# Second convolution: down products five pairs behind the up products instead of eight, the router's transposes and their copy one pair later

**Profiler page.** One profiled execution on the slowest core, in us unless ns is written; L12 is line 12 of the kernel. 1 busy time (PEld: TensorE's weight loads), 2 busy tenths in 40 slices (PEclk: granted clock), 3 DMA queues, 4 the chain that ended last, 5 costly groups with the idle time before them and its releaser, 6 DMA issues. The chain is left out here.

```text
span 1641.1 us, 31607 instructions
## 1 busy us (share of the span) xinstructions
PE 1191.2 (73%) x6568; PEld 951.6 (58%) x6569; DVE 1034.7 (63%) x3853; ACT 648.2 (39%) x1259; POOL 712.4 (43%) x680
## 2 busy tenths in 40 slices
PE   4799922433208999999937989889797099999930
PEld 4799922322207999999924545455454077777730
DVE  7677714755614666666647576767756478888854
ACT  4333303544303444444433465555645134444410
POOL 0100003777772444444444067374645545555520
PEclk9899965555558999999967999999998589999975
DMA  5033288422212222222242022021101122222249
GB/s 210 11 104 109 89 94 271 115 70 58 59 35 59 62 62 63 62 62 63 62 138 67 1 56 62 18 67 40 32 24 35 45 76 78 78 78 75 82 116 261
DMA packets 139200, 129.26 MB, mean 79 GB/s; under 512 B 56292, under 2 KB 119013, under 8 KB 138215
## 3 DMA queue, kind: packets, MB, share of 16 engines
q1 hardware_dynamic: 89396, 79.76, 18.2%
q0 software_dynamic: 19968, 39.44, 7.4%
q10 hardware_dynamic: 29778, 9.45, 2.9%
HBM read 78.66 MB, written 50.99 MB: 79 GB/s over the span
## 5 line engine op out<-in xcount | busy, mean ns | idle before, releaser
L626 POOL DMA_INDIRECT routed<-r_xn,r_slot x320 | 341.6, 1068 | 261.1 <-DVEq L615 147.6
L855 POOL DMA_INDIRECT answers<-e_y,e_dest x304 | 291.0, 957 | 334.4 <-ACT e_y L954 263.3
L1004 DVE COPY e_ht<-e_ps_ht 128x512 f32<-128x512 f32 (+1 forms) x304 | 169.6, 558 | 170.0 <-PE e_ps_ht L891 163.6
L899 PE MATMUL e_ps_y<-w,e_ht 128*128 x1824 | 257.8, 278 | 12.8 <-DVE e_ht L1004 12.8
L899 PEld LDWEIGHTS e_ps_y<-w,e_ht 128*128 128x128 f32 x1824 | 228.3, 192 | 18.3 <-issue 16.9
L1170 PE MATMUL c_pz<-c_c,down 116*120 116x512 f32 (+1 forms) x392 | 193.3, 609 | 0.0
L954 ACT ACTIVATE e_y<-e_ps_y,e_weight 128x128 f32<-128x128 f32 x304 | 111.7, 368 | 202.6 <-PE e_ps_y L899 201.9
L874 PE MATMUL e_ps_x<-ident,e_xg 128*128 128x128 f32 x310 | 86.2, 278 | 96.5 <-DMA e_xg<-routed 96.5
L891 PE MATMUL e_ps_ht<-ident,e_h 128*128 128x128 f32 x912 | 150.5, 274 | 1.2 <-DVE e_h L990 1.2
L881 PE MATMUL e_ps_h<-w1h,e_xl 128*128 x308 | 150.7, 489 | 0.4 <-issue 0.3
L1144 PE MATMUL c_py<-c_xh,gl 121*116 121x512 f32 (+1 forms) x196 | 119.3, 609 | 38.8 <-DVE c_xl L1254 36.6
(11 more groups left out here) (140 smaller groups left out, 2396.0 us busy)
## 6 DMA issues: line engine op xcount, KB each, us to landing
e_xg<-routed SPq DMA_DIRECT2D x318, 66.0 KB, 1.8
answers<-answers SPq DMA_DIRECT2D x32, 480.0 KB, 8.6
c_w<-in_w SPq DMA_DIRECT2D x32, 448.0 KB, 3.4
c_x<-in_xh SPq DMA_DIRECT2D x4, 1536.0 KB, 8.2
routed<-r_xn,r_slot POOLq DMA_INDIRECT x320, 2.4
answers<-e_y,e_dest POOLq DMA_INDIRECT x304
x<-x SPq DMA_DIRECT2D x96, 48.0 KB
w1l<-in_w SPq DMA_DIRECT2D x2, 2048.0 KB, 11.9
```

Source lines behind the costliest of these rows:

```text
L626: ro.nc.gpsimd.indirect_dma_start(ro.xs, bass.IndirectOffsetOnAxis(ap=ro.slot[0:px, q, c:c + 1], axis=0), ro.xn[0:px, q, k, t, :], None).t ...
L855: nc.gpsimd.indirect_dma_start(ys, bass.IndirectOffsetOnAxis(ap=dest[:, s:s + 1], axis=0), y[:, s, :], None).then_inc(stored[s], 16)
L899: ins = nc.tensor.matmul(ps_y[s % 2][:, 0:P], ht[:, s % 2, c * P:(c + 1) * P], wt.w2[:, bass.ds(w + c * P, P)], start=c == 0, stop=c == ch ...
L1004: nc.vector.tensor_copy(ht[:, s % 2, :], ps_ht[s % 2][:, 0:HID]).then_inc(ht_ready, 1)
```

**Timings so far.**

| what | value |
| --- | --- |
| median of three executions | 1640.59 us (1636.65 to 1641.65) |
| the profiled execution, its own time | 1642.87 us |
| its span | 1641.1 us |
| TensorE (PE) busy, share of the span | 1191.2 us, 73% |
| VectorE (DVE) busy | 1034.7 us, 63% |
| GpSimd (POOL) busy | 712.4 us, 43% |
| ScalarE (ACT) busy | 648.2 us, 39% |
| first up product to last up product of the second convolution | 856.5 to 1240.4 us of the span |
| its last scatter starts | 1297.35 us |
| first matmul of the experts behind it | 1309.47 us |

**Computes.**

```python
def _L1_conv_ref(x, bias, up_filter, down_filter):      # x: [16, 128, 24, 24]
    y = _upfirdn2d_sep(x, up_filter, UP, 1, PADDING, float(UP * UP))   # zero-insert by 2, 12 taps
    y = y + bias[None, :, None, None]
    y = jnp.where(y >= 0, y, y * SLOPE) * GAIN
    y = jnp.clip(y, -CLAMP, CLAMP)
    y = _upfirdn2d_sep(y, down_filter, 1, DOWN, (0, 0, 0, 0), 1.0)     # 12 taps, keep every second
    return y

def _L1_ffn_ref(hidden_states, router_w, w1, w2, w3):
    router_logits = x @ router_w
    probs = jax.nn.softmax(router_logits, axis=-1)
    routing_weights, selected_experts = jax.lax.top_k(probs, TOP_K)    # 2 of 8
    ...
    return out

x = x + _L1_conv_ref(_ln_c(x), ...)
t = _to_tokens(x)
t = t + _L1_ffn_ref(_ln_t(t), ...)
```

**Modification.**

`LAG` goes from 8 to 5, so the down products of a pair, and with them `DOWN` and every step counted from it, come three steps earlier. The transposes of a routed tile go from `after(4)` to `after(5)` and their copy by ScalarE from `after(5)` to `after(6)`; the logits stay at `after(7)`.

```diff
@@ -1068,7 +1068,7 @@
         AHEAD = 7
-        LAG = 8
+        LAG = 5
         up_w = lambda m: slice(m * PPX, (m + 1) * PPX)
         last_pair = lambda q: min(ROWS * q + 2 * ROWS - 1, PAIRS - 1)
 
@@ -1180,7 +1180,7 @@
                     route_ranks(ro, pe, ig, q)
                 for ig, p in pair(it, n - LAG):
                     down(ig, p)
-                for ig, q in due(it, n, after(4)):
+                for ig, q in due(it, n, after(5)):
                     route_turn(ro, pe, ig, q)
             pe.wait_ge(bias_split, 1)
             turns(pe, step)
@@ -1224,7 +1224,7 @@
                     norm_root(ro.norm, act, ig, q)
                 for ig, q in due(it, n, after(4)):
                     route_copy_rows(ro, act, ig, q)
-                for ig, q in due(it, n, after(5)):
+                for ig, q in due(it, n, after(6)):
                     route_copy_turned(ro, act, ig, q)
                 for ig, q in due(it, n, SCALE):
                     normalise(ig, q)
```

**Forecast.** It took TensorE, mainly its wait before the transposes, to bound the steady part and GpSimd's scatters the end: 1640.6 - 15 - 4 = 1621.6 us. It predicted 1622 us, between 1607 and 1636 us.

**Effect.** Change in run time: +2.2%.

The changed kernel took 1674.87 us in the median (1669.60 to 1678.89), the kernel before 1639.91 us (1636.35 to 1641.65) beside it: ratio 1.0217, 95% interval 1.0200 to 1.0235. It is 35 us slower. The profiled execution took 1677.29 us, its span is 1675.5 us.

A forecast was written before the change was run, and what follows sets the result against it.

The forecast's parts named there:

- TensorE, as the busiest engine, decides the time of the stage: Steady part of the second convolution: TensorE busiest, 86.40 and 90.93 us of each 100, against VectorE's 70.08 and 64.96.
- the new phase of the router can only help: Routing's phase against the convolution's own norm moves, counted within the gain of some 15 us; no separate size given.
- some 15 of the 25.4 us before the transposes come back: TensorE's wait before the router's transposes: one more step, about 3.3 us, wins some 15 us; the rest becomes later waits.
- ScalarE no longer has both normalisations in one step: On ScalarE, the moved routing phase separates the router's normalisation from the convolution's; no size of its own.
- the last group's slots come some 10 us earlier, a net gain of about 4 us at the end: Behind the last up product: GpSimd's scatters start and end some 10 us earlier, less 5.9 us of down products moved ahead.
- slope and clamp within five steps may be too tight: Down products: lagging ScalarE and VectorE cost TensorE 0.5 us at 60 batches, 30 us, giving 1652 us; chance of slower 0.07.

**Why the prediction was wrong.**

**The main cause.** Bringing the down products nearer also brought the sum and every router step three steps earlier, against a convolution norm that stayed. On VectorE more work now stands between a tile's sum and the shift of its router norm: the convolution norm's measurement (three tiles of five) and its split (two of five). ScalarE stood 56.4 us for that shift instead of 10.1, its copies of the up products and of the transposes came late, and TensorE waited for them. With the down products alone moved from eight to five pairs behind, and sum and router steps left in place, the kernel took 1642.37 us against 1639.12. With the router's steps three earlier too, but the transposes where they were, it took 1674.05. With the router two steps later in the otherwise unchanged kernel, 1670.70 against 1640.66. Where the convolution's norm moved along by three steps, the wait was 17.0 us and the time 1653.21; where the shift only went ahead of slope and clamp in VectorE's order, 34.4 us and 1657.57.

**What stays open.** From sum to shift VectorE took 8.66 us in the mean of the first 16 tiles instead of 6.55. About 1.0 us of that is the norm's measurement and split; about 0.7 us is that VectorE's operations took longer beside GpSimd's adds, which now fell into this stretch for six tiles instead of one. Both left the stretch when the norm moved along, and the two norms' steps on ScalarE came back to where they had met, so no run tells these apart. The 14 us that stayed with the norm moved along are not explained either. One thing that this kernel still had in another place than the kernel before: slope and clamp, which wait for ScalarE's copy of the same step, stand right ahead of the shift for four tiles of five instead of two. No run isolates it there.

**That TensorE, as the busiest engine, decides the time of the stage, and that the new phase of the router can only help: the step that failed.** The forecast took from a busy share of 86 to 91% that only TensorE's own waits count. It put the phase of the router against the convolution's norm down as a gain and gave VectorE's order no cost. The limit was a ring of waits: TensorE needs ScalarE's copies, ScalarE needs VectorE's shifts (56.4 us instead of 10.1), VectorE needs the copies for slope and clamp (120.1 us instead of 72.3). TensorE's waits at the up products, logits, transposes and ranks, 880 us to the last up product, went from 39.6 us (25.4 + 6.4 + 7.8) to 59.5 us (16.6 + 5.2 + 18.3 + 19.4). From 850 us to the last up product it was idle 18.5 us longer and busy 21.9 us longer, together the 40.4 us by which the last up product came later. Of the busy time some 5.9 us are down products moved ahead of the last up product; the rest came at a granted clock of 0.90 instead of 0.93.

**That some 15 of the 25.4 us before the transposes come back: failed.** With the transposes and their copy one pair later alone, that wait vanished, and 15.2 us came up at the logits, as the copy now stood one step before them, and 5.7 us more at the up products. All these waits together went from 39.6 to 35.4 us and the time stayed (ratio 1.0001). The forecast had put such later waits at 10.4 us.

**That ScalarE no longer has both normalisations in one step: true, without a price.** By the steps in the source they met only for one tile of five (step 10) before, and no run shows what that was worth. Working out the same list for VectorE would have shown its measurement and split falling between sum and shift. The forecast spoke of the phase and did not work it out.

**That the last group's slots come some 10 us earlier, a net gain of about 4 us at the end: the size failed.** The first scatter of the last group started 8.4 us before the last up product instead of 0.3 us behind it, so the start of the chain was nearly as forecast. But GpSimd then stood 5.82 us before the next tile's scatters, where it had stood 1.88, and the last scatter followed the last up product by 53.5 us instead of 57.0. So 3.5 us of the 10 reached the end, less than the 5.9 us of down products that moved ahead of the last up product: a loss of some 2.4 us in place of the gain.

**That slope and clamp within five steps may be too tight (the forecast's way to a slower time): the right side, the wrong link.** The down products waited 0.0 us, before and after. The slower time came from router steps which the forecast had counted as a gain.

The Trainium skill says in "PSUM — Partial Sum Buffer", section "Engine vs sequencer instructions", that the queues of ScalarE, VectorE and GpSimd are strict FIFO. The trace agrees: ScalarE's copy of a finished up product stood behind a wait of 7.68 us for the shift.

**What to carry to other kernels.**

In a software pipeline over engines that each walk their own program order, a lag is not one number. Before changing it, list for each engine what falls between a producer and the small result that another engine waits for, step by step modulo the period, and which of it runs beside another engine that can lengthen it. A tiny operation (0.16 us here) that comes 10.9 us behind the sum it follows can stop two other engines. Three ways to try: move the work that the lag is about and leave the steps hung on it in place (no loss and no gain that could be measured here), move the other periodic chain with them (this gave back some 22 of the 35 us), or put short results that others wait for first in their step (some 17 of 35 us).

**What the runs showed of the hardware.**

In the changed kernel the slope of two pairs on VectorE took 1.22 us in most places and 2.57 us at 1059.46 us, where GpSimd was adding answers:

```profile
1059.65 1.28 POOL L1037 TENSOR_TENSOR x<-x,answers 120x512 f32<-120x512 f32 x1
1061.11 2.03 POOL L1039 TENSOR_TENSOR x<-x,answers 120x512 f32<-120x512 f32 x1 [0.18 <-POOL x L1037]
```

The second add also took 2.03 us, where 1.28 us is the median; the first kept its 1.28 us. The clamp behind the slope took 1.63 us instead of 0.69. Beside a later pair of adds two small operations of the choice of experts grew as well, one from 0.14 to 1.14 us and this one from 0.19 us:

```profile
1196.67 1.28 DVE L570 TENSOR_TENSOR r_picked<-r_onehot 120x32 bf16<-120x32 f32 x1
```

The Trainium skill says in "SBUF — State Buffer", section "Who interferes with whom", that a VectorE instruction with two SBUF inputs contends with a GpSimd instruction that reads SBUF. The trace agrees for the slope, which reads its operand twice: it and the second add both grew. The kernel before has the same meeting (2.48 us at 1019.39 us), and slope and clamp of the 56 batches of two pairs took 120.1 us in the kernel before and 120.2 us in the changed one. VectorE's busy time as a whole rose by 6.0 us (1034.7 to 1040.7). So the meetings cost these operations no more in sum; they now fall between a tile's sum and its shift for six tiles of the first 16 instead of one, and there ScalarE waits for them. How much of the 35 us comes from that, no run isolates.

TensorE's granted clock was lower where it waited more. Over 1040 to 1140 and 1140 to 1240 us it was 0.93 and 0.97 before, 0.88 and 0.90 after, and single up products took 0.63 us behind a stand of 6.30 us where they took 0.39 us ahead of it.
